# A decoder layer and a gated attention on one core: both score banks in turn in the early cross batches, and single F32 products in the gated stage

### What is the reference?

```python
h = layernorm(x + multihead(x, x, x, ..., causal=True), ln1_g, ln1_b)
h = layernorm(h + multihead(h, ctx, ctx, ..., causal=False), ln2_g, ln2_b)
ff = relu(h @ ff_w1.T + ff_b1) @ ff_w2.T + ff_b2
q = layernorm(h + ff, ln3_g, ln3_b)
...
qp = q @ Wq + bq;  kp = ctx @ Wk + bk;  vp = ctx @ Wv + bv
w = softmax(einsum('bqd,bkd->bqk', qp, kp) / 16)
x = einsum('bqk,bkd->bqd', w, vp)
gate = concatenate((qp, x), -1) @ Wg + bg
out = x * mask * sigmoid(gate) + q
```

### What does the change do?

The two banks of scores are both used, in turn, by the first 36 score units (batches 0 to 5), and the two banks of turned scores by the first 32 turned units (batches 0 to 3); from then on one bank each, as before. The first tile of each feed-forward layer waits until the cross stream has let go of the second bank. In the gated stage the high and low parts of x, of `fold` and of the gate weights are replaced by one F32 copy each. The scores and the gates are then two F32 products for each half of the rows in place of six F32R ones, and the subtractions that made the low parts, on VectorE in both stages, fall away, with half of the bytes of `fold` and of the gate weights. One GpSimd step of the cross stream moves from slot 4 to slot 5.

```diff
-            for n in range(KT * NC):
-                ot, c = divmod(n, NC)
-                c0, cn = CCH[c]
-                dve.wait_ge(s_ah, n + 1)
-                nc.vector.scalar_tensor_tensor(fold[:, c0 // SC:(c0 + cn) // SC, 1, ot, 0:SC], byb(kps[n % 2], 0, cn), colv[:, ot:ot + 1],
-                                               f32(fold[:, c0 // SC:(c0 + cn) // SC, 0, ot, 0:SC]), ALU.add, ALU.subtract).then_inc(s_al, 1)
-                if n == NC:
-                    remainder(1)
+            remainder(1)
...
-            dve.wait_ge(s_wqgh, 1)
-            nc.vector.tensor_tensor(wqg[:, 1, :, :], two(fps[0]), f32(wqg[:, 0, :, :]), ALU.subtract).then_inc(s_wqgl, 1)
...
+    SOLO_S, SOLO_T = VS * 6, V * 4
+    score_bank = lambda n: sps[n % 2] if n < SOLO_S else s_ps
+    turned_bank = lambda g: stps[g % 2] if g < SOLO_T else st_ps
...
-    wqg = gat("wqg", [P, 2, KT, D], F32R, "a_sq1", half)
-    gxh = [gat(f"xh{i}", [P, KT, S], F32R, *p) for i, p in enumerate((("a_sq2", 0), ("a_sq2", 2 * quarter), ("a_sq3", 0)))]
-    gxl = [gat(f"xl{i}", [P, KT, S], F32R, *p) for i, p in enumerate((("a_sq2", quarter), ("a_sq2", 3 * quarter), ("a_sq3", quarter)))]
+    wqg = gat("wqg", [P, KT, D], F32, "a_sq1", half)
+    gx = [gat(f"x{i}", [P, KT, S], F32, *p) for i, p in enumerate((("a_sq2", 0), ("a_sq2", 2 * quarter), ("a_sq3", 0)))]
...
-    fold = [gat(f"fold{i}", [P, 2, KT, SCE], F32R, "a_sk1", i * 8 * KT * SCE) for i in range(ND)]
+    fold = [gat(f"fold{i}", [P, KT, SCE], F32, "a_sk1", i * 8 * KT * SCE) for i in range(ND)]
...
-                if n == 0:
-                    pe.wait_ge(s_max, NU - 1)
-                atleast(pe, c_max, n)
+                if n < 2:
+                    pe.wait_ge(s_max, NU - 1 + n)
+                atleast(pe, c_max, n - 1 if n < SOLO_S else n)
                 for i, h in enumerate(heads):
-                    last = mt(s_ps[:, i * SC:(i + 1) * SC], sq[c % NSTK][0:KS, h, qt * P:(qt + 1) * P],
+                    last = mt(score_bank(n)[:, i * SC:(i + 1) * SC], sq[c % NSTK][0:KS, h, qt * P:(qt + 1) * P],
...
-                if g == 0:
-                    pe.wait_ge(s_exp, NU - 1)
+                if g < 2:
+                    pe.wait_ge(s_exp, NU - 1 + g)
                 if u == 0:
                     pe.wait_ge(c_shifted[c % 2], 16 * (c // 2 + 1))
-                atleast(pe, c_exp, g)
+                atleast(pe, c_exp, g - 1 if g < SOLO_T else g)
                 for i in range(2):
                     h = 2 * u + i
-                    last = mt(st_ps[0:SC, i * S:(i + 1) * S], skx[c % NSTK][:, h, :], sq[c % NSTK][:, h, :],
+                    last = mt(turned_bank(g)[0:SC, i * S:(i + 1) * S], skx[c % NSTK][:, h, :], sq[c % NSTK][:, h, :],
...
-                    pe.wait_ge(s_exp, NU)
+                    pe.wait_ge(c_exp, SOLO_T)
...
+                    pe.wait_ge(c_max, SOLO_S)
...
-                    mm3(nc.tensor, o, lambda x, kt: (gxh, gxl)[x][c % 3][:, kt, qt * P:(qt + 1) * P], lambda y, kt: fold[c % ND][:, y, kt, :],
-                        range(KT), stop=False)
+                    for kt in range(KT):
+                        mt(o, gx[c % 3][:, kt, qt * P:(qt + 1) * P], fold[c % ND][:, kt, :], start=kt == 0, stop=False)
                     last = mt(o, one[:], cb[c % ND][:], start=False, stop=True)
...
-                    last = mm3(nc.tensor, xo(c)[:, qt * 2 * D + D:(qt + 1) * 2 * D], lambda x, kt: (gxh, gxl)[x][c % 3][:, kt, qt * P:(qt + 1) * P],
-                               lambda y, kt: wqg[:, y, kt, :], range(KT))
+                    for kt in range(KT):
+                        last = mt(xo(c)[:, qt * 2 * D + D:(qt + 1) * 2 * D], gx[c % 3][:, kt, qt * P:(qt + 1) * P], wqg[:, kt, :],
+                                  start=kt == 0, stop=kt == KT - 1)
...
-                nc.scalar.activation(pT[g % NPX][0:SC], st_ps[0:SC, :], ACT.Exp).then_inc(c_exp, 1)
+                nc.scalar.activation(pT[g % NPX][0:SC], turned_bank(g)[0:SC, :], ACT.Exp).then_inc(c_exp, 1)
...
-                nc.scalar.activation(gxh[c % 3][:], two(turned_rows(c)), ACT.Copy).then_inc(g_xh, 1)
+                nc.scalar.activation(gx[c % 3][:], two(turned_rows(c)), ACT.Copy).then_inc(g_x, 1)
...
-                                        s_ps[:, 0:len(heads) * SC].rearrange("p (h k) -> p h k", k=SC),
+                                        score_bank(VS * c + u)[:, 0:len(heads) * SC].rearrange("p (h k) -> p h k", k=SC),
...
-            def gated_x_low(c):
-                if not real(c):
-                    return
-                dve.wait_ge(g_xh, c + 1)
-                nc.vector.tensor_tensor(gxl[c % 3][:], two(turned_rows(c)), f32(gxh[c % 3][:]), ALU.subtract).then_inc(g_xl, 1)
...
-                    cross_part_three(n + 2)
                 if s == 5:
                     cross_scale(n - 2, 1)
+                    cross_part_three(n + 2)
```

More of the change, by code:

```diff
@@ L134, in context_products @@
     wkq = [sb(f"wkq{i}", [P, KT, D], F32R) for i in range(2)]
-    wqg = sb("wqg", [P, 2, KT, D], F32R)
+    wqg = sb("wqg", [P, KT, D], F32)
     parts = nc.alloc_sbuf_tensor_at("x_parts", [P, 3, B, KT, SC], BF16, offset=t.place["a_sq1"])
     rest = [sb(f"rest{i}", [P, 512], F32) for i in range(2)]
-    fold = sb("fold", [P, B, 2, KT, SCE], F32R)
+    fold = sb("fold", [P, B, KT, SCE], F32)
     NRING = len(t.value_stored)
@@ L155, in context_products @@
     small, biases, c_loaded = sem("x_small"), sem("x_biases"), [sem("x_ctx") for _ in range(NC)]
[L156 to L159, removed]
+    names = ("pads", "ch", "cl", "wh", "wl", "k", "kp1", "kr", "kp2", "kp3", "wkq", "wkqh", "wkql", "a", "fold", "w2", "w2h", "w2l", "wqg",
+             "wqgc", "vec", "colv", "rowb", "cb", "cbf", "cbh", "cbl", "vv", "vvc", "vs", "vsc")
+    (s_pads, s_ch, s_cl, s_wh, s_wl, s_k, s_kp1, s_kr, s_kp2, s_kp3, s_wkq, s_wkqh, s_wkql, s_a, s_fold, s_w2, s_w2h, s_w2l, s_wqg,
+     s_wqgc, s_vec, s_colv, s_rowb, s_cb, s_cbf, s_cbh, s_cbl, s_vv, s_vvc, s_vs,
      s_vsc) = (sem("x_" + n) for n in names)
@@ L206, in _ @@
             sp.dma_start(d.cb, f32(cb[:].rearrange("o b x s -> o (b x s)"))).then_inc(cb_stored, 16)
-            sp.wait_ge(s_wqgl, 1)
-            sp.dma_start(d.wqg, f32(wqg[:].rearrange("p x k c -> p (x k c)"))).then_inc(g_stored, 16)
+            sp.wait_ge(s_wqgc, 1)
+            sp.dma_start(d.wqg, wqg[:].rearrange("p k c -> p (k c)")).then_inc(g_stored, 16)
             for i in range(NTOK):
@@ L279, in project_v @@
                     pe.wait_ge(s_wl, 6)
-                    pe.wait_ge(s_wqgl, 1)
+                    pe.wait_ge(s_wqgc, 1)
                 if c == 1:
@@ L297, in _ @@
                     pe.wait_ge(s_kr, KT * NC - 1 + n)
-                atleast(pe, s_al, n - 1)
+                atleast(pe, s_fold, n - 1)
                 mm3(nc.tensor, kps[n % 2][:, 0:cn], lambda x, kt: wkq[x][:, kt, ot * P:(ot + 1) * P],
@@ L304, in _ @@
                 if c < 2:
-                    pe.wait_ge(s_al, KT * NC - 1 + c)
+                    pe.wait_ge(s_fold, KT * NC - 1 + c)
                 atleast(pe, s_cbf, c - 1)
@@ L378, in _ @@
                 act.wait_ge(s_a, n + 1)
-                nc.scalar.activation(fold[:, c0 // SC:(c0 + cn) // SC, 0, ot, 0:SC], byb(kps[n % 2], 0, cn), ACT.Identity,
-                                     bias=colv[:, ot:ot + 1]).then_inc(s_ah, 1)
+                nc.scalar.activation(fold[:, c0 // SC:(c0 + cn) // SC, ot, 0:SC], byb(kps[n % 2], 0, cn), ACT.Identity,
+                                     bias=colv[:, ot:ot + 1]).then_inc(s_fold, 1)
                 if n == NC:
@@ L387, in _ @@
             act.wait_ge(s_wqg, 1)
-            nc.scalar.activation(wqg[:, 0, :, :], two(fps[0]), ACT.Copy).then_inc(s_wqgh, 1)
+            nc.scalar.activation(wqg[:], two(fps[0]), ACT.Copy).then_inc(s_wqgc, 1)
             for i in range(NTOK):
@@ L400, in _ @@
                 if i == 1:
-                    act.wait_ge(s_al, KT * NC)
+                    act.wait_ge(s_fold, KT * NC)
                     act.wait_ge(s_pads, 1)
-                    act.dma_start(d.fold.rearrange("p b x -> p (b x)"), f32(fold[:].rearrange("p b x k s -> p (b x k s)"))).then_inc(a_stored, 16)
+                    act.dma_start(d.fold.rearrange("p b x -> p (b x)"), fold[:].rearrange("p b k s -> p (b k s)")).then_inc(a_stored, 16)
         @block.vector
@@ L475, in _ @@
         def _(pool):
-            nc.gpsimd.memset(f32(fold[:, :, :, :, SC:SCE]), 0.0).then_inc(s_pads, 1)
+            nc.gpsimd.memset(fold[:, :, :, SC:SCE], 0.0).then_inc(s_pads, 1)
             nc.gpsimd.memset(t.ident[:], 0.0).then_inc(const_zeroed, 1)
@@ L634, in causal_cross_feed_gated @@
     stored = [sem("out_stored") for _ in range(2)]
-    names = ("nmr", "half", "onef", "one", "pad", "z", "zg", "h", "ht", "xh", "xl", "sc", "max", "exp", "rec", "p", "pt", "pth",
+    names = ("nmr", "half", "onef", "one", "pad", "z", "zg", "h", "ht", "x", "sc", "max", "exp", "rec", "p", "pt", "pth",
```

(23 more changed lines are left out.)

### What did one profiled run look like?

How to read it: one execution, slowest core, us unless ns; L and a number is a source line. 1 busy time by engine, 2 the same in 40 slices (tenths; PEclk the granted TensorE clock), 3 DMA queues, 4 the chain that set the end, 5 groups by cost and what they waited for, 6 DMA issues and landing times.

```text
span 828.6 us, 19895 instructions
## 1 busy us (share of the span) xinstructions
PE 776.3 (94%) x7200; PEld 636.1 (77%) x7200; DVE 576.1 (70%) x1244; ACT 517.7 (62%) x1224; POOL 462.3 (56%) x582
## 2 busy tenths in 40 slices
PE   6998999999999999789798999999999999999996
PEld 4786777888777766556467888888888888999774
DVE  4535777877787998867878666776677555665754
ACT  5432466555665566565677888788777877756432
POOL 2413477767776676554346666566565677555420
PEclk9999999999999999896689999999999999999968
DMA  9787787986787664363332122222210200112222
GB/s 279 178 274 221 150 135 127 159 134 124 124 126 138 99 97 116 67 137 64 73 83 57 39 53 52 53 49 51 54 41 9 67 9 9 30 57 80 63 80 84
DMA packets 105306, 79.60 MB, mean 96 GB/s; under 512 B 43261, under 2 KB 101967, under 8 KB 104947
## 3 DMA queue, kind: packets, MB, share of 16 engines
q1 hardware_dynamic: 101850, 74.17, 42.6%
q10 hardware_dynamic: 3360, 4.18, 1.5%
HBM read 27.03 MB, written 12.96 MB: 48 GB/s over the span
## 4 chain that ended last, share of the span: by engine, by line
PE 70%; DVE 13%; ACT 4%; issue 4%; DMA 1%; POOL 0%; ACTq 0%; DVEq 0%
PE a_misc L89 13%; PE a_pair L89 12%; PE a_s L1045 10%; PE a_s L810 4%; PE a_pair L834 4%; PE a_pair L1006 4%; PE a_pair L852 3%; PE a_s L808 3%; PE a_pair L991 3%; PE a_pair L1143 3%; PE a_s L89 2%; PE a_s L968 2%; DVE a_nm L1485 2%; DVE c_z L1595 2%; PE a_pair L855 1%
## 5 line engine op out<-in xcount | busy, mean ns | idle before, releaser
L1210 ACT ACTIVATE a_pT<-a_pair 128x512 f32<-128x512 f32 x192 | 113.7, 597 | 80.2 <-PE a_pair L834 72.8
L1991 POOL TENSOR_TENSOR c_hidden<-c_hid,c_hidden 128x256 fp32r<-128x256 f32 x128 | 95.3, 745 | 122.4 <-ACT c_hidden L1374 122.3
L1485 DVE TENSOR_REDUCE a_nm<-a_s 128x2 f32<-128x512 f32 (+1 forms) x192 | 126.9, 677 | 44.8 <-PE a_s L810 44.2
L1340 ACT ACTIVATE a_pT<-a_pair 77x512 f32<-77x512 f32 x128 | 75.4, 589 | 70.5 <-PE a_pair L991 69.9
L1045 PE MATMUL a_s<-c_w,c_hidden 128*128 128x256 f32 x768 | 117.2, 292 | 0.0
L1898 POOL TENSOR_SCALAR_AFFINE_SELECT a_pT<-a_pT 128x256 f32<-128x256 f32 (+1 forms) x192 | 90.9, 493 | 21.6 <-ACT a_pT L1210 21.1
L89 PE MATMUL a_pair<-c_fxh,c_w 128*128 128x256 f32 x512 | 100.0, 288 | 1.0 <-ACT c_hid L1366 1.0
L1045 PEld LDWEIGHTS a_s<-c_w,c_hidden 128*128 128x128 f32 x768 | 98.6, 190 | 0.5 <-issue 0.4
L1660 DVE TENSOR_REDUCE a_nm<-a_s 128x5 f32<-128x385 f32 (+1 forms) x96 | 55.4, 577 | 53.0 <-PE a_s L968 52.9
L89 PEld LDWEIGHTS a_pair<-c_fxh,c_w 128*128 128x128 f32 x512 | 79.3, 191 | 1.2 <-ACT c_hid L1366 1.2
L834 PE MATMUL a_pair<-a_sq,a_sk 98*128 98x256 bf16 (+1 forms) x512 | 75.3, 250 | 3.5 <-ACT a_pT L1210 2.8
(11 more groups left out here) (266 smaller groups left out, 2111.5 us busy)
## 6 DMA issues: line engine op xcount, KB each, us to landing
a_sq<-a_parts SPq DMA_DIRECT2D x96, 128.0 KB, 4.3
a_sk<-a_parts SPq DMA_DIRECT2D x96, 128.0 KB, 4.4
a_sq<-c_parts SPq DMA_DIRECT2D x96, 128.0 KB
x<-in_xT SPq DMA_DIRECT2D x16, 256.0 KB, 5.1
res<-in_x SPq DMA_DIRECT2D x16, 256.0 KB, 5.2
out<-g_fin SPq DMA_DIRECT2D x16, 256.0 KB, 2.1
a_sk<-kc_parts SPq DMA_DIRECT2D x96, 38.5 KB
fold_rows<-x_fold ACTq DMA_DIRECT2D x1, 2496.0 KB, 10.1
```

The source lines that it names most:

```text
L1210: nc.scalar.activation(pT[g % NPT][:], stps[g % 2][:], ACT.Exp).then_inc(s_exp, 1)
L1340: nc.scalar.activation(pT[g % NPX][0:SC], st_ps[0:SC, :], ACT.Exp).then_inc(c_exp, 1)
L1485: nc.vector.tensor_reduce(nm[c % 2][:, QT * heads[0] + qt:QT * heads[-1] + qt + 1:QT], sps[g % 2][:].rearrange("p (h k) -> p h k", h=len(h ...
L1991: nc.gpsimd.tensor_tensor(hl(m), hid[n % NHID][:], f32(hh(m)), ALU.subtract).then_inc(c_hl, 1)
```

### What were the times without the change?

| | before |
|---|---|
| three timed runs | 823.81, 829.08, 830.12 us (median 829.08) |
| the profiled execution's own time, and its span | 831.03 us, 828.6 us |
| TensorE busy | 776.3 us, 94% |
| TensorE weight load busy | 636.1 us, 77% |
| VectorE busy | 576.1 us, 70% |
| ScalarE busy | 517.7 us, 62% |
| GpSimd busy | 462.3 us, 56% |
| mean granted clock of TensorE | 0.964 |
| chain that ended last | 70% TensorE, 13% VectorE, 4% ScalarE, 4% issue |

### Faster or slower?

Faster: a run takes 1.5% less time than it did.

| | before | after |
|---|---|---|
| timed | 828.63 us median (823.81 to 830.12) | 816.16 us median (814.99 to 817.98) |
| ratio of the times | | 0.9847, 95% interval 0.9822 to 0.9873 |
| the profiled execution's span | 828.6 us | 812.6 us |
| TensorE busy | 776.3 us | 762.6 us |
| VectorE busy | 576.1 us | 550.9 us |

By the medians the change makes the kernel 12.5 us faster, by the ratio 1.5%, inside the range on record. The profiled execution of before took 831.0 us, above all its kernel's timed runs here, and that of after 815.0 us, the lowest of its own, so their spans differ by 16 us.

The account below looks back on a forecast made before the run. TensorE was taken as the longest engine, held up by single-bank waits in the early cross batches and by its own products in the gated stage: 829 - 9 - 5 - 2.4 - 1 = 812 us, stated as 814, range 801 to 827.

Parts of the forecast that it names:

- the missing clock: Early cross batches: clock lost with idle time, worth up to 17 us; two thirds of that idle gone gives 5 us back.
- The banks: Early cross batches: two banks in turn let writes overlap reads, taking 9 us off TensorE's 14.4 us of waits.
- The four terms of the forecast: Whole kernel: 9 us for banks, 5 for clock, 2.4 for gated products, 1 for subtractions in both stages.
- the gated products: Gated stage: gates 0.29 us longer, scores 0.44 us shorter; net 0.15 us a batch, 2.4 us in sixteen.
- the context stage: First stage: loses six subtractions that TensorE waited for; 1 us together with the shorter turn from transpose to scores.
- held back from the sum: Whole kernel: the terms summed to 812 us, but the forecast said 814 us.
- The other 1 us: Gated and first stages: shorter turn from transpose to scores and six dropped subtractions, 1 us together.
- The shorter way: Gated stage: taking the subtraction from VectorE shortens the turn from transpose to scores; 1 us together with six first-stage subtractions.

### Why was the prediction right, and where it was not?

**The outcome.** The forecast was 814 us, and 816.2 us was measured. The main cause is the F32 part, the single F32 products with the dropped subtractions: with it alone the kernel took 821.1 us, 8.6 us less than the 829.7 us of the kernel before beside it. The kernel with both banks in turn alone, together with the moved GpSimd step, took 824.1 us, 5.6 us less. The whole change took 816.2 us beside 828.6 us of the kernel before. So the two halves nearly add up: 7.9 us for the F32 part on top of the banks, and 4.9 us for the banks on top of the F32 part. The score bank and the moved GpSimd step were not parted, and what is put down to the banks below is owed to the two together.

**Work and clock.** The mean granted clock differs from execution to execution of one kernel, and the time follows it. In 27 executions of the kernel before, the seven at 0.965 took 831.7 us on average and the four at 0.973 took 827.6 us. A line fitted to the 67 executions of all eight kernels, one slope and an offset for each kernel, gives 0.32 us for each microsecond at half speed (this time taken as 2 x (1 - clock) x time, since the windows below, cut where the clock changes, show 0.50 and 1.00); the executions scatter about it by 0.9 us. The kernel before spent 51.5 us at half speed on average and the changed one 39.2 us: 12.3 x 0.32 = 3.9 us. At 40 us of it in both, the line puts them at 826.0 and 816.6 us. So of 13.3 us between the means some 9.4 us is work and waiting, and about 4 us is the clock. The forecast took 5 us back for the clock, which was near in size. Its reason was not right: it put the missing clock down to TensorE's idle time in the early cross batches, and two thirds of that was to go with the second banks. The F32 part alone, without a second bank and with 18.2 us of idle time there, spent 39.7 us at half speed, as little as the whole change; the banks alone spent 44.5 us. That this term came near is luck in part, and why the clock stays up longer with the F32 part was not found.

**The banks: this step failed.** The forecast was that a second bank gives back as time most of what TensorE waits for the first. Of TensorE's 14.4 us of waits on the score maximum and the exponentials, 9 us were to be taken off as time. The wait on the maximum did fall, from 9.4 to 1.3 us. But TensorE's idle time in the early cross batches was 16.7 us for 16.3 us, and 16.0 us with the banks alone. In the changed kernel the value products waited there 3.6 us for VectorE to read the values before out of their bank and 2.4 us for the exponentials, and the smaller waits grew by nearly 4 us together. The clock has a part in this comparison. With one score bank the idle time was 16.3, 17.3 and 18.2 us in the profiles of three kernels (the one before, the turned bank alone, the F32 part alone) with 40, 31 and 24 us at half speed; with two it was 16.7 us at 31 us and 16.0 us at 27 us. So at like clock the banks took away 0.6 to 2.2 us of idle time, of some 9 us of waits. VectorE was busy 75% of that stretch before and 76% after, and the other rings of buffers there were left at their depth; that a deeper one would give back the rest was not tried. At equal half-speed time the fitted line gives the banks 2.3 us alone and 4.4 us on top of the F32 part, each give or take 1 us or so. The turned bank, which went into the 14.4 us with its 5.0 us, gave nothing by itself: with two banks for the turned scores alone the kernel took 830.3 us for 829.7, and the wait only moved to the score maximum. The four terms of the forecast make 17.4 us. Measured they are 2.3 to 4.4 us for the banks, 3.9 us for the clock, 2.2 us for the gated products and 2.0 us for the context stage, 10.4 to 12.5 us together. The time still fell near the forecast because 2 us had been held back from the sum and one other term, the context stage, was larger than forecast.

**The gated products: right in size.** Twelve F32R products of 256 columns in 1.43 us became eight F32 records in 1.73 us (forecast 1.72), and the scores with their bias products fell from 1.49 to 1.05 us a batch (forecast 0.44 us less; 0.38 us of it lies in the products themselves, 0.06 in the bias products). Net 0.14 us a batch, 2.2 us in sixteen. The two records for each plain F32 product stand in the traces: the 32 products of the mix are 64 records (L1143 of the kernel before), and in the changed kernel the 64 products of the gates are 128 (L1126) and the 64 of the scores 128 (L1097), while the 192 F32R products of the gates before are 192 records. That eight records of 256 columns take as long as four of 512 was an estimate from the mix; measured, it is 1.73 us for 1.72. The stretch beside the feed-forward, at full clock in both, is 1.6 us shorter; it holds the scores of ten batches and the gates of nine, 10 x 0.44 - 9 x 0.30 = 1.7 us. TensorE does set the pace there: with twelve F32R products for the gates in the changed kernel (with the same x and weights in all three products of a pair of tiles, so that the gates are not the reference's) that stretch went from 98.1 to 95.6 us.

**The other 1 us: under-sized, and in part for the wrong reason.** It was given for the shorter way from the transpose to the scores and for six subtractions of the context stage together. The shorter way is worth nothing that the times show: with the subtraction of x put back the kernel took 816.4 us for 816.2 (1.0 us more at equal half-speed time, within the scatter). The subtractions of the context stage are worth more than was given: their waits on TensorE fell away, and the stage is 2.0 us shorter over four profiles with them and four without. With them put back the kernel took 817.4 us, 1.2 us more (2.1 us at equal half-speed time), though the ranges overlap.

**The tail.** The profiled execution of before has 13.6 us at half speed in its last 50 us, where the same batch takes 10.5 us in place of 5.7; the changed one has none there before its last product (1.00 from 769.1 to 806.2 us). That batch and the gates after it are 5.7 of the 7.4 us between the two tails (50.9 and 43.5 us), and the shorter tail isn't all owed to the F32 products. With the banks alone, and no F32 product changed, the tail also shrank, to 47.2 us at a clock of 0.94, and with twelve F32R products for the gates in the otherwise changed kernel the slow stretch came back (48.1 us at 0.84). What decides whether it falls there was not settled. In both the kernel before (1.31 us) and the changed one TensorE idles before that batch's gates, until VectorE has finished a layer norm and the gating of an earlier batch, and the changed one idles 2.1 us in one piece without a drop behind it:

```profile
778.44 1.99 PE L1126 MATMUL a_pair<-g_wqg,g_x 128*128 128x256 f32 x8 [2.08 <-DVE g_gated L1805]
```

In the early cross batches of the kernel before TensorE is idle for 17% of the time, waiting at most 2.1 us in one piece, and its granted clock falls from 1.00 to 0.50 and rises again, while the 250 us behind them, 2% idle, keep 1.00. But the share of idle time alone doesn't tell, as the first 73.9 us of the kernel, 14% idle, keep 1.00 too. Nor is it shown that the banks are the cause here: with both in turn, 31 us of that stretch are still at a clock of 0.50, for 41. Four windows of the kernel before show the clock fall, rise and fall again:

```profile
339.60:346.40 6.80, 5.09 (x42) 3.27 (x43) 6.59 (x19) 3.29 (x6) 1.90 (x4) 0.50 0.03 6
346.40:373.70 27.30, 21.84 (x264) 14.88 (x262) 19.27 (x41) 16.65 (x34) 15.46 (x25) 1.00 0.56 122
373.70:387.40 13.70, 13.10 (x79) 8.83 (x80) 9.55 (x21) 6.36 (x13) 5.01 (x5) 0.50 0.42 82
387.40:394.20 6.80, 5.67 (x65) 3.83 (x64) 5.07 (x9) 4.58 (x9) 2.71 (x3) 1.00 0.17 32
```

### What carries over to other kernels?

A second accumulator bank can remove the wait that it is aimed at and give back little of it as time: here some 9 us of waits went and only 0.6 to 2.2 us of idle time with them. Before counting such a wait, find which buffer TensorE waits on next, and how full the engine is that empties it. Idle times are best compared between profiles with the same time at half speed. Whether a single F32 product wins against three F32R ones went here with the columns: with 78 it won (1.05 us a batch for 1.49, bias products included), with 256 it lost (1.73 for 1.43), and each is worth pricing by itself. When a kernel has stretches at half clock, compare at equal granted clock as well as by the median, since here 3.9 of 13.3 us came with it.

### What did the runs show of the hardware that was not expected?

- A plain F32 product stands in the trace as two records, an F32R one as one (for the gates 128 for 64 products in the changed kernel, 192 for 192 in the one before). With 78 columns a record took 0.11 us (eight in 0.41 + 0.48 us, L1097 of the changed kernel), the same as an F32R product of 78 columns (twelve in 0.60 + 0.67 us, the scores of the kernel before), while at 256 columns a record took 0.216 us (eight in 1.73 us, L1126) and an F32R product 0.12 us (twelve in 1.43 us, the gates of the kernel before). So the gain of the short ones comes from the count: eight records for twelve products.
- One microsecond at half clock costs 0.32 us of the whole time here, not 0.5. Part of the reason shows in the early cross batches: with one score bank TensorE idled 18.2 us there with 24 us at half speed (the F32 part alone) and 16.3 us with 40 (the kernel before), which fits that slower products take up some of the time in which it waits for others.
- Less work for TensorE in the tail (gates 0.3 us shorter a batch) went with a longer tail in the one execution that was profiled, 48.1 us for 44.0, as the clock was at half speed for 2 x (1 - 0.84) x 48.1 = 15 us of it, the last idle microseconds included.
